# First attention: the scaling of the probabilities moved to GpSimd, and a new order of TensorE's unit

## What was changed

VectorE's four scaling instructions go. GpSimd scales in place: first the context's 64 columns into their second copy, then all 320 columns of the four tiles. The probabilities get two buffers instead of `prob` and `probn`. TensorE's unit now begins with the product with V and ends with the transposes of the next unit; the third transposed chunk goes to the bank of the first. The two halves of the product with Wo, the queries and the scores have banks of their own; K and V go through the banks of queries, scores and the product with V. Query projections run four units ahead, in two parts.

```diff
-QLEAD = 3
+QLEAD = 4
-        prob = sb(r0, "prob", [P, 4, KVL0])
-        probn = sb(r0, "probn", [P, 4, NCH0 * P])
+        prob = sb(r0, "prob", [P, 2, 4, NCH0 * P])
+        pT_bank, wo_bank = [bank_t[0], bank_t[1], bank_t[0]], [bank_b, bank_t[2]]
-        k_bank = (bank_b, bank_o, bank_a)
-        v_bank = (bank_b, bank_a, bank_o)
+        kv_bank = (bank_a, bank_s[1], bank_o)
         def pe_unit0(pe, g, i, last):
-            pe_pT(pe, g, i, (0, 1))
+            pe_pv(pe, g, i)
             if blk:
                 pe_q(pe, g, i + QLEAD, 0)
-            pe_pT(pe, g, i, (2,))
+            if ahead:
+                pe_scores(pe, g, i + 2, 0)
+                pe_scores(pe, g, i + 2, 1)
             if blk:
                 pe_q(pe, g, i + QLEAD, 1)
-            pe_pv(pe, g, i)
-            if blk:
-                pe_q(pe, g, i + QLEAD, 2)
-            if ahead:
-                pe_scores(pe, g, i + 2, 0)
-                pe_scores(pe, g, i + 2, 1)
-            pe_wo(pe, g, i, 0, last)
             if ahead:
                 pe_scores(pe, g, i + 2, 2)
                 pe_scores(pe, g, i + 2, 3)
-            pe_wo(pe, g, i, 1, last)
+            pe_wo(pe, g, i, 0)
...
+            if nxt:
+                pe_pT(pe, g, i + 1, (0, 1))
+            pe_wo(pe, g, i, 1)
...
+            if nxt:
+                pe_pT(pe, g, i + 1, (2,))
-        def ve_norm(ve, g, i, first=False):
+        def ve_rec(ve, g, i):
             ve.wait_ge(a_exp, per_g(4 * UNITS0, g) + 4 * i + 4 + 2)
-            ve.wait_ge(a_dup, per_g(UNITS0, g) + i)
-            ve.reciprocal(rinv[:, :], rsum[:, :]).then_inc(a_rec, 1)
-            ve.wait_ge(a_rec, per_g(UNITS0, g) + i + 1)
-            if not first:
-                ve.wait_ge(a_t, per_g(3 * UNITS0, g) + 3 * i - 1)
-            for j in range(4):
-                ve.tensor_scalar(probn[:, j, 0:SEQ], prob[:, j, 0:SEQ], rinv[:, j:j + 1], None,
-                                 ALU.mult).then_inc(a_norm, 1)
+            ve.reciprocal(rinv[:, i % 2, :], rsum[:, i % 2, :]).then_inc(a_rec, 1)
         def ve_unit0(ve, g, i, last):
-            ve_pT(ve, g, i, 0)
-            ve_pT(ve, g, i, 1)
-            ve_pT(ve, g, i, 2)
-            if not (last and i == UNITS0 - 1):
-                ve_norm(ve, g, i + 1)
+            if nxt:
+                ve_rec(ve, g, i + 1)
             ve.wait_ge(a_ohi, per_g(UNITS0, g) + i + 1)
             ve.tensor_tensor(oT_lo[:, :], bank_o[:, :], f32(oT_hi[:, :]), ALU.subtract).then_inc(a_olo, 1)
             if ahead:
                 ve_max(ve, g, i + 2, 0)
                 ve_max(ve, g, i + 2, 1)
             if blk:
                 ve_q(ve, g, i + QLEAD)
-            ve_add0(ve, g, i, 0)
             if ahead:
                 ve_max(ve, g, i + 2, 2)
                 ve_max(ve, g, i + 2, 3)
+            ve_add0(ve, g, i, 0)
...
+            if nxt:
+                ve_pT(ve, g, i + 1, 0)
+                ve_pT(ve, g, i + 1, 1)
...
+            if nxt:
+                ve_pT(ve, g, i + 1, 2)
             ve_add0(ve, g, i, 1)
-        def po_dup(po, g, i):
-            po.wait_ge(a_t, per_g(3 * UNITS0, g) + 3 * i)
+        def po_norm(po, g, i):
             po.wait_ge(a_rec, per_g(UNITS0, g) + i + 1)
-            src = prob[:, :, SEQ:KVL0].rearrange("p j (r n) -> p j r n", r=1).broadcast_to([P, 4, 2, CTX])
-            r = rinv[:, :].rearrange("p (j r n) -> p j r n", r=1, n=1).broadcast_to([P, 4, 2, CTX])
-            po.tensor_tensor(probn[:, :, SEQ:NCH0 * P].rearrange("p j (r n) -> p j r n", r=2), src, r,
+            p3, r3 = prob[:, i % 2], rinv[:, i % 2, :].rearrange("p (j n) -> p j n", n=1)
+            po.tensor_tensor(p3[:, :, KVL0:NCH0 * P], p3[:, :, SEQ:KVL0], r3.broadcast_to([P, 4, CTX]),
                              ALU.mult).then_inc(a_dup, 1)
+            po.wait_ge(a_dup, per_g(UNITS0, g) + i + 1)
+            po.tensor_tensor(p3[:, :, 0:KVL0], p3[:, :, 0:KVL0], r3.broadcast_to([P, 4, KVL0]),
+                             ALU.mult).then_inc(a_norm, 1)
```

More of the change, by code:

```diff
@@ L122, in flamingo_two_layers @@
         nmax = sb(r0, "nmax", [P, 4])
-        rsum = sb(r0, "rsum", [P, 4])
-        rinv = sb(r0, "rinv", [P, 4])
+        rsum = sb(r0, "rsum", [P, 2, 4])
+        rinv = sb(r0, "rinv", [P, 2, 4])
         r0.close()
@@ L344, in _ @@
             load_kv(sp, 0, wk0, wv0, 0)
-            sp.dma_start(prob[:, :, 0:BATCH * CTX], ctxT.rearrange("(c p) n -> p c n", p=P)).then_inc(s_ctx, 16)
+            sp.dma_start(prob[:, 0, :, 0:BATCH * CTX], ctxT.rearrange("(c p) n -> p c n", p=P)).then_inc(s_ctx, 16)
             for n in range(RING):
@@ L448, in per_g @@
             return g * n
-        Q_PARTS = ((0,), (1,), (2, 3))
+        Q_PARTS = ((0, 1), (2, 3))
         def pe_q(pe, g, blk, part):
@@ L462, in pe_q @@
                          (lambda c: xT_hi[:, c, half * 512:(half + 1) * 512], lambda c: xT_lo[:, c, half * 512:(half + 1) * 512]),
-                         chunks=Q_PARTS[part], first=part == 0, last=part == 2)
-            if part == 2:
+                         chunks=Q_PARTS[part], first=part == 0, last=part == 1)
+            if part == 1:
                 mm.then_inc(a_q, 1)
@@ L479, in pe_scores, with pT_chunk @@
             mm.then_inc(a_s, 1)
+        def pT_chunk(i, j, c):
+            return prob[:, i % 2, j, c * P:(c + 1) * P]
         def pe_pT(pe, g, i, chunks):
@@ L483, in pe_pT @@
                 if c == 0:
-                    pe.wait_ge(a_norm, per_g(4 * UNITS0, g) + 4 * i + 4)
+                    pe.wait_ge(a_norm, per_g(UNITS0, g) + i + 1)
+                    if i:
+                        pe.wait_ge(a_tlo, per_g(3 * UNITS0, g) + 3 * i)
                 if c == 2:
                     pe.wait_ge(a_dup, per_g(UNITS0, g) + i + 1)
-                    pe.wait_ge(a_acc, per_g(2 * UNITS0, g) + 2 * i + 2)
+                    pe.wait_ge(a_tlo, per_g(3 * UNITS0, g) + 3 * i + 1)
                 for j in range(4):
-                    mm = pe.transpose(bank_t[c][:, j * P:(j + 1) * P], probn[:, j, c * P:(c + 1) * P], ident[:, :])
+                    mm = pe.transpose(pT_bank[c][:, j * P:(j + 1) * P], pT_chunk(i, j, c), ident[:, :])
                 mm.then_inc(a_t, 1)
@@ L507, in pe_pv, with pe_wo @@
             mm.then_inc(a_pv, 1)
-        def pe_wo(pe, g, i, c, last):
+        def pe_wo(pe, g, i, c):
             par = (i // 4) % 2
@@ L514, in pe_wo @@
                 pe.wait_ge(a_olo, per_g(UNITS0, g) + i + 2)
[L515 to L518, removed]
+            pe.wait_ge(a_acc, per_g(2 * UNITS0, g) + 2 * i + c + 1)
             for hh in range(2):
@@ L521, in pe_wo @@
                 for n, (o, w) in enumerate(((oT_hi, wo_hi), (oT_hi, wo_lo), (oT_lo, wo_hi))):
-                    mm = pe.matmul(dst[:, :], o[:, q0:q0 + P], w[:, par, hh, :], start=hh == 0 and n == 0,
+                    mm = pe.matmul(wo_bank[c][:, :], o[:, q0:q0 + P], w[:, par, hh, :], start=hh == 0 and n == 0,
                                    stop=hh == 1 and n == 2)
@@ L547, in pe_v @@
             for q in range(4):
-                mm = pe.transpose(v_bank[n][:, q * P:(q + 1) * P], vT[:, 4 * n + q, :], ident[:, :])
+                mm = pe.transpose(kv_bank[n][:, q * P:(q + 1) * P], vT[:, 4 * n + q, :], ident[:, :])
             mm.then_inc(a_v, 1)
@@ L554, in pe_unit0 @@
             blk = not (last and i + QLEAD >= UNITS0)
-            pe_pT(pe, g, i, (0, 1))
+            nxt = not (last and i + 1 >= UNITS0)
+            if i == 14 and not last:
+                pe.wait_ge(a_klo, per_g(3, g) + 4)
+            if i in (11, 12, 13) and not last:
+                pe.wait_ge(a_vTc, per_g(3, g) + 3 + i - 10)
+            pe_pv(pe, g, i)
             if blk:
                 if i == 14 and not last:
-                    pe.wait_ge(a_klo, per_g(3, g) + 4)
-                if i == 0:
-                    pe.wait_ge(a_vlo, per_g(3, g) + 3)
+                    pe.wait_ge(a_klo, per_g(3, g) + 5)
                 pe_q(pe, g, i + QLEAD, 0)
-            pe_pT(pe, g, i, (2,))
+            if ahead:
+                pe_scores(pe, g, i + 2, 0)
+                pe_scores(pe, g, i + 2, 1)
             if blk:
                 pe_q(pe, g, i + QLEAD, 1)
-            if i == 14 and not last:
-                pe.wait_ge(a_klo, per_g(3, g) + 6)
-            pe_pv(pe, g, i)
+            if ahead:
+                pe_scores(pe, g, i + 2, 2)
+                pe_scores(pe, g, i + 2, 3)
+            pe_wo(pe, g, i, 0)
+            if not last:
+                if i in (10, 11, 12):
+                    if i == 10:
+                        pe.wait_ge(a_wkv_lo, g + 2)
+                    pe_vT(pe, bank_o, i - 10)
+                if i in (13, 15):
+                    if i == 13:
+                        pe_k(pe, 2)
+                    else:
+                        pe_v(pe, 2)
+                    pe.wait_ge(a_qlo, per_g(UNITS0, g) + i + QLEAD + 1)
+                    if i == 13:
+                        pe_k(pe, 0)
+                    else:
+                        pe_v(pe, 0)
```

(187 more changed lines are left out.)

5 lines of the change are left out of this document (2 added, 3 removed).

## What the kernel has to compute

```python
def xattn0(latents, context, Wq, Wk, Wv, Wo):      # 32 heads of 128, 4 key/value heads, 64 context rows
    hidden = concatenate([context, latents], axis=1)          # 320 keys per batch
    q = (latents @ Wq).reshape(b, 256, 4, 8, 128)
    k, v = (hidden @ Wk), (hidden @ Wv)                       # 4 heads of 128
    attn = softmax(einsum('bqhgd,bkhd->bhgqk', q, k) / sqrt(128))
    return einsum('bhgqk,bkhd->bqhgd', attn, v).reshape(b, 256, 4096) @ Wo
x = x + tanh(g_xattn[0]) * xattn0(layernorm(x), ctx, ...)
```

## Where the time went without the edit

| | us |
|---|---|
| time, median of 3 runs (lowest to highest) | 1725.06 (1717.65 to 1730.06) |
| span of the profiled execution | 1725.1 |
| first attention's units, first to last transposes of probabilities | 56.0 to 858.4 |
| busy over the span: PE, DVE, ACT, POOL | 1598.7, 1206.2, 794.5, 479.8 |
| VectorE's scaling L785, 256 instructions | 196.3 (826 ns mean; 339 least, 342 median, 2494 most) |
| VectorE's low part of vw (second attention) out of PSUM L1516, 128 instructions | 87.5 (684 ns mean) |

### One profiled run, no edit

How to read it: one execution, slowest core, us unless ns; L and a number is a source line. 1 busy time by engine, 2 the same in 40 slices (tenths; PEclk the granted TensorE clock), 3 DMA queues, 4 the chain that set the end, 5 groups by cost and what they waited for, 6 DMA issues and landing times.

```text
span 1725.1 us, 25445 instructions
## 1 busy us (share of the span) xinstructions
PE 1598.7 (93%) x8824; PEld 1366.5 (79%) x8824; DVE 1206.2 (70%) x1942; ACT 794.5 (46%) x1574; POOL 479.8 (28%) x312
## 2 busy tenths in 40 slices
PE   6889998999988998999799998899999999989999
PEld 5778777778777887778688787888888888877887
DVE  5788768787778867888841525788888888885232
ACT  3444444444444444444443333555545545544443
POOL 3121112121112111221244444445444544520000
PEclk8999999999999999999999999999999999999999
DMA  5000100001000000000023333011111201002222
GB/s 179 13 25 13 37 25 17 23 19 31 25 27 14 24 13 25 25 19 13 7 82 102 91 105 98 25 49 49 36 36 49 61 24 36 21 4 56 73 67 86
DMA packets 102480, 74.44 MB, mean 43 GB/s; under 512 B 33904, under 2 KB 89200, under 8 KB 102384
## 3 DMA queue, kind: packets, MB, share of 16 engines
q1 hardware_dynamic: 102384, 73.23, 14.4%
HBM read 71.12 MB, written 2.10 MB: 42 GB/s over the span
## 4 chain that ended last, share of the span: by engine, by line
PE 60%; DVE 18%; issue 13%; POOL 5%; ACT 3%; DVEq 0%; DMA 0%; SPq 0%; POOLq 0%; ACTq 0%
PE bank_a L438 12%; PE bank_s L438 6%; PE bank_b L522 6%; PE bank_s L478 5%; PE bank_t L522 5%; PE bank_o L438 5%; PE bank_t L489 5%; DVE probn L785 5%; PE bank_t L975 4%; PE bank_o L506 3%; PE bank_b L438 3%; DVE vw_lo L1516 2%; POOL q_rms L1620 2%; PE bank_b L975 1%; PE bank_t L1224 1%
## 5 line engine op out<-in xcount | busy, mean ns | idle before, releaser
L900 POOL TENSOR_TENSOR probn<-prob,rinv 128x512 f32<-128x512 f32 x64 | 68.4, 1068 | 673.4 <-DVE rinv L780 673.4
L663 ACT ACTIVATE prob<-bank_s,nmax 128x320 f32<-128x320 f32 x256 | 133.1, 525 | 188.5 <-DVE nmax L775 188.5
L785 DVE TENSOR_SCALAR probn<-prob,rinv 128x256 f32<-128x256 f32 x256 | 196.3, 826 | 2.3
L438 PE MATMUL bank_a<-xT_hi,wq_hi 128*128 128x512 f32 (+1 forms) x512 | 185.1, 361 | 1.9 <-DVE qT_lo L790 1.1
L438 PE MATMUL bank_a<-xT_hi,wq_lo 128*128 128x512 f32 (+1 forms) x512 | 173.8, 340 | 0.0
L438 PE MATMUL bank_a<-xT_lo,wq_hi 128*128 128x512 f32 (+1 forms) x512 | 173.1, 338 | 0.0
L715 ACT ACTIVATE pT_hi<-bank_t 128x512 fp32r<-128x512 f32 x192 | 107.7, 598 | 60.6 <-PE bank_t L489 60.4
L775 DVE TENSOR_REDUCE nmax<-bank_s 128x1 f32<-128x320 f32 x256 | 115.2, 484 | 5.2 <-PE bank_s L478 3.1
L813 DVE TENSOR_TENSOR pT_lo<-bank_t,pT_hi 128x512 fp32r<-128x512 f32 x128 | 82.4, 686 | 44.7 <-ACT pT_hi L715 44.7
L522 PE MATMUL bank_b<-wo_hi,oT_hi 128*128 128x512 f32 x128 | 56.2, 439 | 57.3 <-DVE oT_lo L830 51.9
L489 PE MATMUL bank_t<-ident,probn 128*128 128x128 f32 x768 | 105.9, 274 | 2.5 <-issue 2.3
(11 more groups left out here) (238 smaller groups left out, 4780.1 us busy)
## 6 DMA issues: line engine op xcount, KB each, us to landing
stage<-in_wq SPq DMA_DIRECT2D x16, 512.0 KB, 3.7
stage<-in_wo SPq DMA_DIRECT2D x16, 512.0 KB, 3.4
stage<-in_wq1T SPq DMA_DIRECT2D x16, 512.0 KB, 3.7
stage<-in_wo1T SPq DMA_DIRECT2D x16, 512.0 KB, 3.6
stage<-in_wg0T SPq DMA_DIRECT2D x22, 256.0 KB, 3.0
stage<-in_wu0T SPq DMA_DIRECT2D x22, 256.0 KB, 3.4
stage<-in_wd0T SPq DMA_DIRECT2D x22, 256.0 KB, 3.4
stage<-in_wg1T SPq DMA_DIRECT2D x28, 128.0 KB, 2.3
```

The source lines that it names most:

```text
L438: mm = pe.matmul(out_ap, a(c), b(c), start=first and c == chunks[0] and n == 0, stop=last and c == chunks[-1] and n == len(passes) - 1)
L663: ac.activation(prob[:, j, :], bank_s[j % 2][:, 0:KVL0], ACT.Exp, bias=nmax[:, j:j + 1], accum_out=rsum[:, j:j + 1]).then_inc(a_exp, 1)
L785: ve.tensor_scalar(probn[:, j, 0:SEQ], prob[:, j, 0:SEQ], rinv[:, j:j + 1], None, ALU.mult).then_inc(a_norm, 1)
```

## A guess before measuring

TensorE was taken to bound the first attention. 1725 - 60 (waits) - 10 (lower clock) + 14 (third chunk, start, K and V changes) = 1669 us; predicted 1665 us, range 1645 to 1692.

## On the chip

New time over old: 0.9726, so faster.

| | before | after |
|---|---|---|
| time, median (lowest to highest), us | 1726.13 (1717.65 to 1730.06, 4 runs) | 1678.57 (1676.76 to 1679.27, 4 runs) |
| ratio, 95% interval | | 0.9726 (0.9698 to 0.9755) |
| span of the profiled execution, us | 1725.1 | 1677.0 |
| busy PE, DVE, ACT, POOL, us | 1598.7, 1206.2, 794.5, 479.8 | 1597.8, 1012.5, 786.7, 598.0 |
| first and last transposes of probabilities start at, us | 56.0, 858.4 | 61.0, 804.8 |

The change took 47.6 us off. TensorE's busy time is the same; VectorE lost 194 us and GpSimd gained 118 us. The last row splits the difference of the two spans, 48.1 us: the first transposes came 5.0 us later, first to last took 743.8 us in place of 802.4 (58.6 less), and what follows took 872.2 in place of 866.7 (5.5 more).

What follows compares the result with a forecast made beforehand.

Steps and rivals of the forecast that it cites:

- this mechanism and this path: First attention: VectorE's scaling stands still under GpSimd, so TensorE waits before Wo, 51.9 us in 30 waits.
- 60 us for the waits: TensorE's waits before Wo go: 51.9 us by the profile's waits, or 62 us by 32 units at 1.94.
- 10 for the lower clock behind them: First attention: TensorE runs at the lower clock after some waits before Wo; 10 us taken back.
- the unit lengths of 10.44 and 12.38 us: First attention: 10.44 us where TensorE never waits, 12.38 where GpSimd also makes a weight's low part.
- GpSimd's scaling is hidden: Each unit: scaling takes 3.3 to 3.7 us, may start 2 us in, is needed after 7.7, so costs nothing.
- VectorE's remaining work out of PSUM: Each unit: VectorE keeps about 7 us of work out of PSUM, expected not to stand still.
- 14 us: All added cost: 10 us for the third transposed chunk, 4 us for the start and K and V changes.
- 10 for the third transposed chunk: Chunk waits for the first's low part, is needed about 1.4 us later: 0.15 us a unit, 10 us.
- 4 for the start and the three changes of K and V: First attention's start and three changes of K and V: 4 us added in all.
- The strongest rival named: GpSimd and VectorE block each other; scaling over 9 us, units over 12.4, about 1770 us; slower by over 1%: 0.03.

## Looking back

### Why the prediction was right, and where its terms were off

**The main cause.** Before, VectorE's four scaling instructions (0.34 us each when alone) stood still while GpSimd ran its 2.44 us subtraction for a weight; they took 4.06 us, the low part of the product with V came late, and TensorE waited for it ahead of Wo. Shown by one wait added to the kernel before, which lets GpSimd begin that subtraction only after the scaling: 1647.2 us in place of 1724.8 (ratio 0.955, 0.951 to 0.959), the four scalings 1.93 us in a unit with a weight's work, TensorE's waits for that low part 1.2 us in place of 51.9. Moving the scaling to GpSimd, with nothing else changed, does the same: 1650.6 us. The prediction named this mechanism and this path, and both held.

The Trainium skill says, on the page "SBUF — State Buffer", section "Who interferes with whom", that a VectorE instruction in a two-port mode, which `tensor_scalar` in SBUF can enter, and a GpSimd instruction exclude each other for the whole instruction. The page also says that on this chip `tensor_reduce`, or an instruction with at most one input in SBUF outside those modes, does not contend. The traces agree: the longest of the 256 scalings took 2.49 us, the length of GpSimd's 2.44, while the subtraction out of PSUM kept its 0.69 us beside GpSimd. In which mode the scaling ran, no run here shows.

**What was removed was worth more than forecast.** The prediction took 60 us for the waits and 10 for the lower clock behind them. The kernel with the one added wait shows both together: 78 us. The clock was the mis-sized part. Over 100 to 700 us the mean granted clock was 0.97 before, 0.99 after and 1.00 with the added wait, and 0.03 x 600 is up to 18 us. The units say the same. Of the 32 with a weight's work, 20 were 1.9 to 2.1 us longer before than with the added wait, and 12 were 3.4 to 3.7 us longer, since the clock fell behind their wait: an estimate of 63 us for waits and 19 for the clock. In one of the 12, after a wait of 1.76 us, six matmuls of Wo took 2.12 us and six of the scores 1.60, in place of 1.39 and 0.87, and the unit took 14.02 us. I had read the unit lengths of 10.44 and 12.38 us from the last quarter of the stage, where no wait ahead of Wo was followed by a lower clock.

**GpSimd's scaling is hidden.** Forecast 3.3 to 3.7 us and out of the way; measured 0.61 + 2.32 us, and TensorE waited for it once, for 3.7 us, before the first transposes of the stage. VectorE's remaining work out of PSUM did not slow down, as assumed: the low part of the product with V took 0.69 us beside GpSimd's scaling too.

**The step that failed is the size of what the rest of the change adds.** The prediction allowed 14 us: 10 for the third transposed chunk, at 0.15 us a unit, and 4 for the start and the three changes of K and V. The changed kernel is 28 us slower than the one with the scaling moved alone (1678.6 against 1650.6), and most of the miss is in the 4 us, which came to about 16.

The third chunk was named rightly: the unit now begins with the product with V, and the chunk's high part (0.60 us) and low part (0.69 us) end after the six matmuls ahead of it. A unit takes 10.77 us against 10.44 and, in every other unit, 10.50 to 10.58. Over the 35 regular units (those without K or V work) this makes 10 us, 0.28 each, and nine units that also hold a part of V's projection add 2. Putting those two matmuls after half of the query projection, and one maximum earlier, won only 5 us (1673.4), because the next scores then waited for their exponentials: this order has several chains that end almost together.

The other 16 us: the start lost 3.7. The first transposes waited 3.70 us for GpSimd's first scaling, which came behind four query projections through one bank (each about 3.1 us and then 1.3 us for its high and low parts) where there were three. The first unit took 1.5 us more. In three units ScalarE rounds a K/V weight (1.05 us) ahead of the high part of a transposed chunk, and they took 11.6 us, 1.2 more each, 3.5 in all; this term the prediction did not have. The last three units of a group, with the K and V of the next one, and the unit behind them cost 6.1 us over the three changes of group. In these lie three waits at the product with V, 7.2 us in all, for nothing that the profile shows; where the scaling was moved alone there are two such, 2.5 us, at the transposes. Their cause stays open. What follows the 60th unit lost 1.4.

**The sum.** Forecast -70 + 14 = -56, and 1665 as the likeliest, 4 us below this sum; measured -76 for the move of the scaling alone and +28 for the rest, together -48. Both terms were too small and partly cancelled, so that the time, 1678.6, lay in the range but 14 us above the likeliest. That it came so near is in part luck.

**The new order by itself is a loss.** With the new order, banks, buffers and lead, but the scaling left on VectorE, the kernel took 1799.3 us. Nothing in the prediction said so; it priced the order as a small cost beside the move. It was the move that made it bearable. The strongest rival named, GpSimd and VectorE holding each other up all through the unit, did not occur: GpSimd's scaling took 2.93 us, and no regular unit passed 10.80 us.

### What to carry to other kernels

When an instruction's longest run is several times its median, look at what another engine runs in that time before moving any work: one wait that delays an engine with slack can be worth more than a new schedule. Price the waits together with the matmuls behind them, at the clock that the stretch itself shows, and read unit lengths from all of the stage. Price the rare units (the first, those with other work) one by one: here they cost more than the regular ones. A unit whose first product depends on the transposes just before it needs the time of their high and low parts as distance; filling one gap in such a schedule may only hand the wait to the next chain.

### What the runs showed of the hardware

- The standing still shows on both engines, but little on GpSimd's side. Before, GpSimd's 128x512 instruction took 1.04 us in 48 of 64 units, where it began 0.04 us after VectorE's first scaling, and that scaling took 1.23 to 1.24 us in place of 0.34. In the other 16 it began 0.11 to 0.13 us after it; VectorE's first kept its 0.35 us, GpSimd's took 1.14 us and VectorE's second 1.13.
- VectorE's four scalings, 1.37 us by the median of 0.34, take 1.9 to 2.0 us even beside GpSimd's short instructions, and 4.06 to 4.18 us, in 32 of 64 units, with the weight's instruction behind those.
- Of the waits ahead of Wo in the 32 units with a weight's work, 27 lasted 1.74 to 1.82 us. Twelve of these were followed within 1.4 us by the lower clock level (128x320 matmuls starting 0.27 us apart in place of 0.14 to 0.15), and the others, of the same lengths, were not, nor the five waits of 1.67 us in the last quarter.
